# Order of the four folding products of a quad, and W1's and W3's pieces in rows of 2 KB, in a transformer block on eight cores

## The diff under test

A quad's four products change from (row 0 left, row 0 right, row 1 right, row 1 left) to (row 0 right, row 1 left, row 0 left, row 1 right), and the blocks they are copied to from (1, 0, 2, 8) to (0, 8, 1, 2). ScalarE's wait for the earlier store of the same half moves from the first copy of a quad to the third. Row 0 of a quad is now in use until the third product, row 1 until the fourth; the `t1b` loads are issued accordingly. In SyncE's program the loads go by positions of the unit, `store_hid` stands at position 2 instead of ahead of the unit, and the first group of the last stage is loaded a little earlier; at the start `load_wv(0)` stands ahead of `load_x(0)`. A piece of W1 or W3, 1 MB, lies in DRAM as four blocks of 128 rows of 2 KB, where it lay as 128 rows of 8 KB; its place in SBUF is the same.

```diff
-    w1 = nc.dram_tensor("w1", [2 * NP, 128, 2048], F32, kind="ExternalInput").ap()
-    w3 = nc.dram_tensor("w3", [2 * NP, 128, 2048], F32, kind="ExternalInput").ap()
+    w1 = nc.dram_tensor("w1", [2 * NP, 4, 128, 512], F32, kind="ExternalInput").ap()
+    w3 = nc.dram_tensor("w3", [2 * NP, 4, 128, 512], F32, kind="ExternalInput").ap()
...
+            load_wv(0)
             load_x(0)
-            load_wv(0)
...
-                eng.dma_start(out=cols(raw, n % 3, 2048),
-                              in_=(w1, w3)[s % 2][(s // 2) * 2 + n % 2]).then_inc(raw_in[n % 3], 16)
+                eng.dma_start(out=cols(raw, n % 3, 2048).rearrange("p (b x) -> p b x", x=512),
+                              in_=(w1, w3)[s % 2][(s // 2) * 2 + n % 2].rearrange("b p x -> p b x")
+                              ).then_inc(raw_in[n % 3], 16)
...
-                    eng.wait_ge(fold_full, 256 + 2 * (n - 3) + 2)
+                    eng.wait_ge(fold_full, 256 + 4 * ((n - 3) // 2) + 3 + (n - 3) % 2)
...
             for u in range(NU):
-                if u % 2 == 0 and u >= 2:
-                    store_hid(u // 2 - 1)
+                if u == NU - 2:
+                    load_group(0)
...
-                for f in folds(u):
-                    n = (f - 257) // 2 + 3
-                    if f >= 256 and f % 2 == 1 and n < 2 * HT:
-                        load_t1(n)
+                for pos in range(7):
+                    if pos == 2 and u % 2 == 0 and u >= 2:
+                        store_hid(u // 2 - 1)
+                    for f in fold_at[u][pos]:
+                        n = 2 * ((f - 256) // 4) + f % 4 + 1
+                        if f >= 256 and f % 4 >= 2 and n < 2 * HT:
+                            load_t1(n)
...
-                if u >= NU - 2:
-                    load_group(u - NU + 2)
+                if u == NU - 1:
+                    load_group(1)
...
                     if j == 0 and n >= 2:
                         eng.wait_ge(fsum, 4 * (n - 1))
+                    if j == 2 and n >= 2:
                         eng.wait_ge(ws_out[n % 2], 16 * (n // 2))
...
-                    eng.activation(out=blocks(wsb)[:, base + (1, 0, 2, 8)[j], :], in_=src, func=AF.Copy,
+                    eng.activation(out=blocks(wsb)[:, base + (0, 8, 1, 2)[j], :], in_=src, func=AF.Copy,
...
-                    row, right = ((0, 0), (0, 1), (1, 1), (1, 0))[j]
+                    row, right = ((0, 1), (1, 0), (0, 0), (1, 1))[j]
...
-        return np.ascontiguousarray(w.transpose(1, 4, 6, 0, 3, 5, 2)).reshape(2 * NP, 128, 2048)
+        return np.ascontiguousarray(w.transpose(1, 4, 0, 3, 6, 5, 2)).reshape(2 * NP, 4, 128, 512)
```

## The program it belongs to

```python
def fwht(x):                      # Walsh-Hadamard along the last axis, scaled by 1/sqrt(n)
    ...
xn = _layernorm(x, axis=-1)       # x: (8, 2048, 2048) f32

# attention, 16 heads that share their scores, rank 64
qf = xn @ Wq.T; kf = xn @ Wk.T
scores = einsum('hr,bir,bjr->bhij', ones((16, 64)), qf, kf)
attn = softmax(scores)
v = (xn @ Wv.T).reshape(b, s, 16, 128).transpose(0, 2, 1, 3)
att = (attn @ v) back to (b, s, 2048) @ Wo.T

# feed-forward, hidden size 8192
hidden = silu(xn @ W1.T) * (xn @ W3.T)
ffn = fwht(hidden) @ W2.T

out = x + att + ffn
```

## Baseline

| what | value |
|---|---|
| median of the runs | 3278.62 us |
| profiled execution, its own time | 3271.16 us |
| its span, slowest core (core 6) | 3269.6 us |
| spans of the eight cores | 3237.7 to 3269.6 us |
| TensorE busy in the span | 3149.0 us (96%) |
| VectorE, ScalarE, GpSimd busy | 1402.7, 839.8, 956.4 us |
| chain that ended last: TensorE, DMA, VectorE | 84%, 6%, 4% |
| `raw` loads: count, KB each, median us to landing | 128, 1024, 9.3 |
| `t1b` loads | 128, 256, 4.9 |
| `s_ws` stores from `wsb` | 64, 896, 6.5 |

### Its profile

One profiled execution on the slowest core, in us unless ns is written; L12 is line 12 of the kernel. 1 busy time (PEld: TensorE's weight loads), 2 busy tenths in 40 slices (PEclk: granted clock), 3 DMA queues, 4 the chain that ended last, 5 costly groups with the idle time before them and its releaser, 6 DMA issues.

```text
span 3269.6 us, 41698 instructions; the slowest of 8 cores (3237.7 to 3269.6 us)
## 1 busy us (share of the span) xinstructions
PE 3149.0 (96%) x14592; PEld 1417.7 (43%) x14592; DVE 1402.7 (43%) x1770; ACT 839.8 (26%) x1201; POOL 956.4 (29%) x609
## 2 busy tenths in 40 slices
PE   7999999999999999999988989999899999999999
PEld 3544444444444444444433434444344444444444
DVE  2537253555555554566666676675111110111111
ACT  2544012444344444333333333332000000000000
POOL 3120223554636464444443443443000000000000
PEclk9999999999999999999999999999999999999999
DMA  8765526989877787567767667664999979887861
GB/s 285 249 210 181 177 81 148 210 201 207 198 192 198 206 193 207 181 193 211 227 201 216 187 197 244 203 221 133 300 320 286 296 277 287 252 256 244 262 226 69
DMA packets 316473, 705.92 MB, mean 216 GB/s; under 512 B 76784, under 2 KB 205808, under 8 KB 278640
## 3 DMA queue, kind: packets, MB, share of 16 engines
q1 hardware_dynamic: 189664, 513.95, 50.9%
q10 hardware_dynamic: 103424, 138.43, 12.3%
q0 software_dynamic: 23184, 50.87, 10.1%
HBM read 525.44 MB, written 197.13 MB: 221 GB/s over the span
## 4 chain that ended last, share of the span: by engine, by line
PE 84%; DMA 6%; DVE 4%; SPq 2%; issue 2%; ACT 1%; ACTq 0%; POOL 0%; DVEq 0%; POOLq 0%
PE ps L1202 40%; PE ps L1229 28%; PE ps L1053 7%; PE ps L1021 6%; PE ps L1157 3%; DMA s_ws<-wsb 3%; SPq L401 2%; DMA raw<-w 1%; DMA wof<-wo 1%; DVE wsb L606 1%; DVE wsb L608 1%; DVE wsb L604 1%; DVE wsb L601 1%; DMA wvf<-wvb_ 0%; DMA t1b<-s_t 0%
## 5 line engine op out<-in xcount | busy, mean ns | idle before, releaser
L1202 PE MATMUL ps<-xq,wset 128*128 128x512 bf16 x7168 | 1649.3, 382 | 21.9 <-DVE sil L703 9.4
L1202 PEld LDWEIGHTS ps<-xq,wset 128*128 128x128 bf16 x7168 | 703.9, 98 | 881.9 <-issue 52.0
L1229 PE MATMUL ps<-db,da 128*128 128x512 bf16 x4480 | 969.9, 380 | 16.4 <-DMA db<-s_ws 16.3
L1229 PEld LDWEIGHTS ps<-db,da 128*128 128x128 bf16 x4480 | 438.6, 98 | 547.6 <-issue 21.3
L484 POOL TENSOR_TENSOR wset<-raw 128x1024 bf16<-128x1024 f32 x128 | 304.6, 2389 | 884.7 <-PE ps L1202 643.0
L779 DVE TENSOR_TENSOR acc<-acc,ps 128x1024 f32<-128x1024 f32 x96 | 113.4, 1218 | 870.8 <-PE ps L1229 806.3
L498 POOL TENSOR_TENSOR wset<-raw 128x1024 bf16<-128x1024 f32 x128 | 313.0, 2467 | 3.8 <-PE ps L1202 3.2
L1021 PE MATMUL ps<-wob,wvb 128*128 128x512 bf16 x1024 | 230.9, 385 | 23.8 <-POOL wob L441 15.8
L952 ACT ACTIVATE wsb<-ps 128x512 bf16<-128x512 f32 x256 | 149.6, 597 | 282.5 <-PE ps L1157 167.9
L941 ACT ACTIVATE t1ev<-ps 128x512 bf16<-128x512 f32 x256 | 152.2, 595 | 270.1 <-PE ps L1157 270.0
L553 POOL DMA_DIRECT2D acc<-x x32 | 16.8, 530 | 540.4 <-DMA out<-acc 359.2
(11 more groups left out here) (75 smaller groups left out, 1913.5 us busy)
## 6 DMA issues: line engine op xcount, KB each, us to landing
db<-s_ws SPq DMA_DIRECT2D x70, 2048.0 KB, 14.0
raw<-w SPq DMA_DIRECT2D x128, 1024.0 KB, 9.3
s_hs<-hid SPq DMA_DIRECT2D x64, 896.0 KB, 6.4
s_ws<-wsb ACTq DMA_DIRECT2D x64, 896.0 KB, 6.5
da<-s_hs SPq DMA_DIRECT2D x56, 1024.0 KB, 10.1
w2b<-w POOLq DMA_DIRECT2D x128, 256.0 KB, 6.6
s_t<-t1ev ACTq DMA_DIRECT2D x128, 256.0 KB, 5.9
t1b<-s_t SPq DMA_DIRECT2D x128, 256.0 KB, 4.9
```

Of the source, the lines that this page charges most:

```text
L1202: mm = eng.matmul(bank(ubank(u, pos)), wset[m][:, (i - 1) * 1024 + d * 128:(i - 1) * 1024 + (d + 1) * 128], xq[:, XBLK[i] * 8192 + d * 102 ...
L1229: mm = eng.matmul(ps[:, PAIR[tt] * 1024 + c * 512:PAIR[tt] * 1024 + (c + 1) * 512], da[slot][:, kk * 512 + tt * 128:kk * 512 + (tt + 1) * ...
```

## Forecast, written ahead of the run

The prediction took TensorE, 96% busy, to bound the kernel. Its terms summed as 3278.6 - 35 (waits) - 12 (clock) + 20 (t1b loads) = about 3250 us; it predicted 3248 us, from 3213 to 3290.

## On the chip

The kernel now needs 0.68% less time.

The changed kernel takes 0.9932 of the time of the kernel before (95% interval 0.9913 to 0.9951), some 22 us less of 3279. The profiled execution took 3272.6 us, the longest of the seven that the ratio keeps (3253.9 to 3272.6 us); its span is 3271.0 us on core 6, 3219.9 to 3271.0 us over the cores. On core 6, the slowest in both, the two profiles therefore show no gain; over the eight cores the mean span falls from 3255.3 to 3242.7 us.

What follows compares the result with a forecast made beforehand.

Steps and rivals of the forecast that it cites:

- That the waits for wsb come from the store: Second folding stage: ScalarE's copies are late because of the store; moving that wait removes 35 of TensorE's 43 us of waits.
- The t1b loads: Second folding stage: 10 to 15 of 64 quads miss by 1 to 2 us, some 20 us back as waits for t1b.
- the slower outcome that was feared: Raw loads hold up nearly every t1b load, 64 waits of 2 us, clock loss unchanged: about 3364 us; slower: chance 0.04.
- The rows of 2 KB were counted as nothing: W1's and W3's pieces: same bytes moved, no large TensorE wait for wset, so nothing counted for the rows.
- The moved first loads: At the kernel's start: the reordered first loads are worth at most 5 us.
- The clock: Second folding stage: 19 spells at lower granted clock after waits, 1 us or less each, give back 10 to 15 us.

## Review

### Why the prediction was right in its time and partly wrong in its reasons

The time was forecast at 3248 us, 30 us below before; measured were 22 us. The main cause of what was gained is not that ScalarE's wait for the store moved, but that SyncE issues its loads in another order. SyncE's moves (other than the t1b loads) give 0.4%: alone, with everything else as before, the kernel took 0.9957 of the time, 14 us. That this is above all the first group of the last stage, loaded ahead of a store of the hidden layer, is read from the traces and was not run alone. The reordered quads (products, blocks, ScalarE's wait and the t1b loads together) give another 0.6 to 0.8%, 19 to 27 us: with rows of 8 KB and both parts it took 0.9874 on one chip and 0.9898 on another. Half of that or more comes with the t1b loads alone: issued later, with SyncE's moves and all else as before, the kernel took 0.9916, 13 us less than with the moves alone (the intervals just overlap), and the fold stage (from the first to the last of the 256 products on t1b) 827.5 us in place of 843.7. Moving ScalarE's wait from the first to the third copy adds 0.3 to 0.5% with rows of 8 KB, and nothing that shows with the rows of 2 KB of the changed kernel. And the rows of 2 KB take 0.4 to 0.6% back, 12 to 19 us, to the measured 0.9932.

Point by point:

- **That the waits for wsb come from the store** (35 of 43 us to go, by moving ScalarE's wait for the store from the first to the third of a quad's copies). This step failed. On the core of the forecast TensorE's waits for the copies fell by 23 us, from 43.3 to 20.3, and over the eight cores by 17, from 36.3 to 19.7, although ScalarE's wait for the store fell from 91.8 to 2.0 us. With the wait alone put back at the first copy, ScalarE waited 72.0 us for the store and TensorE still only 18.4 us for the copies. With the wait at the second copy, a quad's two rows taken in turn and the t1b loads as before, ScalarE's wait was 35.4 us and TensorE's 30.9. Most of ScalarE's wait for the store was slack. Followed back in the trace before, from each of TensorE's waits to the last idle time of ScalarE ahead of the copy, only 8.4 of the 36.3 us begin at the store (10.5 of 43.3 on the forecast's core); 24.0 begin where ScalarE stands at a silu that waits for VectorE, and the rest at ScalarE's casts of W1's and W3's pieces. With rows of 8 KB the move does win that small part: TensorE's waits for the copies were 25.6 us with the wait at the first copy, 6.7 of them begun at the store, and 17.9 and 16.9 with it at the third.
- **What holds the copies instead, and why the later t1b loads help.** In the kernel before, at one of the long waits, a piece of W1 or W3 came late, GpSimd's sums of it ran beside VectorE's sums of the quad, and ScalarE stood at the silu that waits for VectorE. The timeline of those engines:

```profile
1654.83 2.35 POOL L484 TENSOR_TENSOR wset<-raw 128x1024 bf16<-128x1024 f32 x1 [15.90 <-DMA raw<-w]
...
1658.81 5.00 POOL L498 TENSOR_TENSOR wset<-raw 128x1024 bf16<-128x1024 f32 x2
1659.05 2.56 DVE L606 TENSOR_TENSOR wsb<-wsb 128x512 bf16<-128x512 bf16 x1
...
1661.54 2.56 DVE L608 TENSOR_TENSOR wsb<-wsb 128x512 bf16<-128x512 bf16 x1
1664.02 0.68 DVE L707 TENSOR_TENSOR sil<-ps,rbuf 128x512 f32<-128x512 f32 x1
...
1664.79 0.60 ACT L925 ACTIVATE sil<-ps 128x512 f32<-128x512 f32 x1 [7.92 <-DVE sil L707]
...
1665.28 1.08 ACT L952 ACTIVATE wsb<-ps 128x512 bf16<-128x512 f32 x2
```

  TensorE's next fold product starts at 1666.1 us after 3.54 us of idling. Read backwards: the copy it waited for began at 1665.3 us because ScalarE had stood 7.92 us for VectorE, and VectorE's two sums of 128x512 had taken 2.56 us each, beside GpSimd's adds, where the same lines take 0.42 us as a rule. GpSimd was at work only then because it had waited 15.90 us for the raw load. The Trainium skill, "SBUF — State Buffer", section "SBUF: two separate sides", says that VectorE and GpSimd share a pair of ports as an exclusive lock, which blocks an operation of VectorE with two inputs from SBUF while GpSimd reads SBUF; the 2.56 us beside GpSimd's adds agree.

  The piece was late because of a t1b load ahead of it in SyncE's program. SyncE's timeline of that place before, and of the same place in the changed kernel:

```profile
1637.22 8.93 SPq L365 DMA_DIRECT2D t1b<-s_t  x2
1646.30 0.82 SPq L353 DMA_DIRECT2D raw<-w  x2
```

```profile
1650.92 13.27 SPq L366 DMA_DIRECT2D t1b<-s_t  x3
1664.34 1.00 SPq L353 DMA_DIRECT2D raw<-w  x2
1677.84 0.34 SPq L366 DMA_DIRECT2D t1b<-s_t  x1
```

  Before, the second t1b load of that line waits until a quad's second product is done, and the two raw loads are issued behind it, 0.9 us after that product's start at 1645.4 us. In the changed kernel the same product starts at 1673.7 us, and the raw loads were issued 9.4 us ahead of it, since the t1b loads now follow the third and fourth products. This happens at three places of the stage: in the four profiled kernels with the t1b loads as before, the raw loads are issued 0.9 us after the start of the second product at each of them, in the seven profiles with the later loads 4.7 to 9.9 us ahead of it. With the loads as before ten of TensorE's waits a core (24.0 to 25.7 us) go back to a silu, with the later loads seven (15.1 to 16.1 us), whatever the rows, the order and ScalarE's wait; the three that are gone are those at these places.
- **The t1b loads.** Some 20 us of new waits were forecast, because an odd row has three folds to land in and not five. Right in mechanism, and 13.2 us in size (11.2 in a second profile), in seven waits a core: the slower outcome that was feared, 64 waits of 2 us, did not come. They all but vanish with the old order of rows (0.0 us). The later issue has a good side that was not seen, the one above: with those loads issued after the third and fourth product and all else of the quads as before, the kernel took 0.9916 against 0.9957 (the intervals just overlap), GpSimd waited 127 us for raw pieces in the stage in place of 146, and VectorE's sums of the quads took 227 us in place of 245.
- **The rows of 2 KB were counted as nothing**, because no large wait of TensorE was for W1's and W3's pieces. This step failed too. With rows of 8 KB the changed kernel took 0.9874 in place of 0.9932, and side by side on one chip 0.9898 in place of 0.9934 (there the intervals overlap; the fold stage is 17 us shorter, 18 in the first pair). They act through the neighbour on the queue: by the means of the eight cores pieces landed in 10.3 to 10.6 us in place of 9.1 to 9.4, the t1b loads behind them in 5.0 to 5.3 in place of 4.7, and the waits for t1b were 11 to 13 us in place of 2 to 6. With the old quads, whose t1b loads have five folds, the rows' size changed nothing (0.9959 and 0.9957). So the cost looks like that of a load without slack behind a larger one. That is not the whole of it: with ScalarE's wait at the first copy the t1b loads have the same three folds, and the rows of 2 KB cost nothing that shows (0.9913, and 0.9926 with rows of 8 KB). Nor did moving ScalarE's wait pay with them (0.9913 at the first copy, 0.9932 at the third), since only 0.8 us of TensorE's waits began at the store there; why that is less than the 6.7 us with rows of 8 KB stays open.
- **The moved first loads were priced at 5 us at most**, and the earlier load of the last stage's first group was not priced at all. All of SyncE's moves together gave 14 us. In the changed kernel that group's last load was issued 14.3 us earlier; with the moves alone the handover from the up stage to the last shrank from 2.4 to 0.2 us and the last stage from 983.1 to 974.9 us, where TensorE's waits for that stage's operands fell from 15.6 to 5.9 us. The up stage's first half, up to the last fold product on W2's pieces, did not gain: it took 796.2 us before, 806.3 with the moves alone and 800.6 in the changed kernel. Over the ten profiles with the moves it lies between 795.9 and 807.2; what makes the spread was not tried.
- **The clock.** Some 12 us beside 35 us of waits were forecast to come back. In the profiles the fold stage shortens by 1.6 us for each us less of TensorE's waits for the copies and for t1b in it: from 37.4 us of waits and 849.0 us (the quads put back) to 19.0 us and 818.8 us (rows of 8 KB); a line through all eleven profiles, by all of TensorE's idle time in the stage, gives 1.5. The step was sound and somewhat low: the forecast counted 1 us or less a wait, where the row it cites shows 1.63 (16 products in 5.25 us in place of 3.62). In the changed kernel, after 4.49 us of idling, the next eight products took 3.13 us in place of 1.89 at a granted clock of 0.50.

The sum came out near by luck: its errors offset each other. In the stage that it priced, 27 us were to go (35 and 12 less 20), and the profiles show 7.6, in a second profile of the changed kernel 12.5. What it did not price, the first group of the last stage, gave 8.1 us in the handover and the last stage. And the 12 to 19 us that the rows cost, a part of them in the waits for t1b that it had counted, hid about as much of a gain that it had not foreseen, the 13 us of the later t1b loads.

### What to carry to other kernels

A wait of the busiest engine for another engine's copy is not explained by the longest wait of that other engine: go through the timeline of single waits, and see what it was doing just then. A load with little slack is at the mercy of what stands ahead of it on its queue, so the cost of a change to a big transfer is looked for in the small ones behind it. A load that waits for its buffer also holds back every load behind it in its engine's program, so look at what a moved load stood in front of. And a load for the next stage that stands behind a store in program order is worth moving up even where the table of waits shows only a few us for it.

### What the runs showed of the hardware that was not expected

The same 1 MB per piece, in 512 rows of 2 KB in place of 128 rows of 8 KB, landed in 10.3 to 10.6 us in place of 9.1 to 9.4 (medians of 128 loads, means of eight cores, two profiles each). VectorE's sum of two 128x512 operands in bf16 took 2.56 us beside GpSimd's adds, where its median is 0.42. One us of TensorE's idle time cost 1.5 to 1.6 us in this stage, by the means over eight cores.
